# Order of scatters and weight subtractions on GpSimd in a fused graph and mixture-of-experts kernel

## The diff under test

GpSimd's two weight subtractions of a row tile were both issued ahead of that tile's two scatters. Now the first is issued, then the two scatters, then the second. The subtraction itself, its waits and the semaphores are unchanged; it is in a function of its own now.

```diff
+                def weight_low(e, u):
+
+                    pool.wait_ge(w_hi, 4 * e + u + 1)
+                    src = wst[:, u % 2, :] if u < KD else wst[:, u % 2, :].rearrange("p (c d) -> p c d", c=4)
+                    if u < KD:
+                        hi, lo = (w1s[:, bass.ds(e, 1), a, u, :].rearrange("p a h -> p (a h)") for a in range(2))
+                    else:
+                        c = (u - KD) * 4
+                        hi, lo = (w2s[:, bass.ds(e, 1), c:c + 4, a, :].rearrange("p a c d -> p (a c) d")
+                                  for a in range(2))
+                    nc.gpsimd.tensor_tensor(lo, src, hi, ALU.subtract).then_inc(w_lo, 1)
+
                 def body(r, weights):
                     for s in range(2):
                         i = 2 * r + s
-                        for u in ((2 * s, 2 * s + 1) if weights else ()):
-                            e = r - 1
-                            pool.wait_ge(w_hi, 4 * e + u + 1)
...
-                            nc.gpsimd.tensor_tensor(lo, src, hi, ALU.subtract).then_inc(w_lo, 1)
+                        if weights:
+                            weight_low(r - 1, 2 * s)
                         if not (isinstance(i, int) and i < 2):
                             dispatch(i - 2, s)
+                        if weights:
+                            weight_low(r - 1, 2 * s + 1)
```

## What the kernel has to compute

```python
x = x + adj @ (layernorm(x) * W)            # adj 3327 x 3327, x 3327 x 256, f32
z = layernorm(x)
score = z @ Wg + bg                         # 8 experts, each row takes its top 2
weight = softmax(top2(score))
h = relu(z @ W1[e] + b1[e])                 # 256 -> 1024
x = x + sum over the two e of weight * (h @ W2[e] + b2[e])
```

## The kernel as it stood

| | |
|---|---|
| median of 3 runs | 740.78 us (735.71 to 744.05) |
| span of the profiled execution | 734.2 us |
| PE busy | 653.7 us (89%) |
| DVE busy | 503.4 us (69%) |
| ACT busy | 322.8 us (44%) |
| POOL busy | 287.4 us (39%) |
| first scatter of a tile to that of the next, 81.57 to 245.07 (weights staged) | 13.6 us, mean of 12 |
| the same, 281.50 to 329.53 (no weights staged) | 12.0 us, mean of 4 |
| PE busy, 81 to 243 us | 150.69 of 162.00 us |
| PE busy, 262 to 330 us | 67.18 of 68.00 us |

### Profiler output for the unedited kernel

How to read it: one execution, slowest core, us unless ns; L and a number is a source line. 1 busy time by engine, 2 the same in 40 slices (tenths; PEclk the granted TensorE clock), 3 DMA queues, 4 the chain that set the end, 5 groups by cost and what they waited for, 6 DMA issues and landing times. The chain is left out here.

```text
span 734.2 us, 18114 instructions
## 1 busy us (share of the span) xinstructions
PE 653.7 (89%) x4788; PEld 470.8 (64%) x4789; DVE 503.4 (69%) x1517; ACT 322.8 (44%) x599; POOL 287.4 (39%) x363
## 2 busy tenths in 40 slices
PE   1599899999898999999916999999999999999991
PEld 1267566666565667777716777777777777776760
DVE  4957677676676777667662777776777667776771
ACT  3646566665564653333302443343334333443331
POOL 3564354444354441111120244344344434343443
PEclk9889999999999999999967999999999999999997
DMA  8457678677576674646143233332233323332332
GB/s 288 159 179 275 235 243 273 208 271 255 198 260 246 205 279 148 217 156 206 47 156 78 38 69 54 64 72 51 57 72 72 62 46 72 72 68 44 71 43 29
DMA packets 53386, 103.49 MB, mean 141 GB/s; under 512 B 5421, under 2 KB 45675, under 8 KB 50155
## 3 DMA queue, kind: packets, MB, share of 16 engines
q1 hardware_dynamic: 40058, 84.71, 35.3%
q0 software_dynamic: 12064, 17.18, 12.3%
q10 hardware_dynamic: 1232, 1.20, 0.5%
HBM read 80.36 MB, written 22.71 MB: 140 GB/s over the span
## 5 line engine op out<-in xcount | busy, mean ns | idle before, releaser
L794 PE MATMUL acc<-hid,adjT 128*128 128x512 f16 x676 | 233.6, 386 | 9.2 <-POOL hid L483 9.2
L796 PE MATMUL acc<-hid,adjT 128*128 128x256 f16 x676 | 186.8, 276 | 0.0
L1117 PE MATMUL tp<-adj_in,w1s 128*128 128x256 f16 (+1 forms) x1488 | 160.2, 265 | 2.7 <-issue 2.1
L1132 PE MATMUL acc<-w2s,hid 128*128 x456 | 149.9, 379 | 2.2 <-issue 1.2
L1117 PEld LDWEIGHTS tp<-adj_in,w1s 128*128 x1488 | 137.4, 98 | 21.9 <-issue 4.8
L416 ACT ACTIVATE adjT<-tp 128x640 f16<-128x640 f32 (+1 forms) x156 | 97.7, 627 | 89.3 <-PE tp L779 82.0
L653 DVE SCALAR_TENSOR_TENSOR adjT<-tp,adjT 128x640 f16<-128x640 f32 (+1 forms) x156 | 112.9, 729 | 33.3 <-ACT adjT L416 32.3
L779 PE MATMUL tp<-ident,adj_in 128*128 128x128 f32 x676 | 105.4, 284 | 31.5 <-DVE adjT L653 20.0
L980 POOL DMA_INDIRECT out_dram<-adj_in,zi x62 | 96.8, 1560 | 91.4 <-ACT adj_in L932 78.2
L1134 PE MATMUL acc<-w2s,hid 128*128 x456 | 124.3, 273 | 0.0
L779 PEld LDWEIGHTS tp<-ident,adj_in 128*128 128x128 f32 x676 | 79.8, 145 | 59.3 <-DVE adjT L653 29.1
(11 more groups left out here) (132 smaller groups left out, 628.8 us busy)
## 6 DMA issues: line engine op xcount, KB each, us to landing
adj_in<-in_adj_dram SPq DMA_DIRECT2D x24, 1663.5 KB, 9.4
wst<-in_L_ffn_W_dram SPq DMA_DIRECT2D x32, 512.0 KB
adj_in<-x_rows SPq DMA_DIRECT2D x31, 260.0 KB, 3.3
hid<-in_L_ffn_b_dram SPq DMA_DIRECT2D x31, 128.0 KB
out_dram<-xin SPq DMA_DIRECT2D x26, 128.0 KB, 3.5
xin<-in_x_dram SPq DMA_DIRECT2D x25, 128.0 KB
x_rows<-padrow POOLq DMA_DIRECT2D x7, 260.0 KB, 3.9
adj_in<-in_adj_dram SPq DMA_DIRECT2D x1, 1455.6 KB, 8.0
```

What stands on the lines that cost most here:

```text
L794: nc.tensor.matmul(acc[s][:, :, :], adjT[:, g % NBUF, 0, b * P:(b + 1) * P], hid[:, blk, :, :], start=(blk == 0), stop=False, skip_group_c ...
L796: last = nc.tensor.matmul(acc[s][:, 1, :], adjT[:, g % NBUF, 1, b * P:(b + 1) * P], hid[:, blk, 0, :], start=False, stop=(blk == NT - 1), ...
L1117: last = nc.tensor.matmul(h_ps[c // 2][:, c % 2, slots], w, xT[:, s, xv, k, slots], start=(k == 0 and n == 0), stop=(k == KD - 1 and n == 2))
L1132: nc.tensor.matmul(acc[h][:, :, :], hsp[:, s, 0, c, at], w, start=(c == 0), stop=False, skip_group_check=True)
```

## A guess before measuring

The late adjacency load was taken to bound tiles with weights: (12.0 + 18.1) / 2 = 15.0 us a tile, 1.4 us more over 14 to 15 tiles, about 20, taken as 18. Forecast 759 us, 746 to 769 in 8 of 10 cases.

## Timing with the edit

The edit cost 0.64% of the run time.

The changed kernel takes 745.84 us (median of 20 runs, 736.95 to 779.47), the kernel before 736.79 us (20 runs, 734.59 to 744.05). The ratio of the two is 1.0064, with a 95% interval of 1.0039 to 1.0089. That ratio leaves out eight of the changed kernel's 20 runs, those from 751.5 to 779.5 us, which lie over 1.5% above its fastest; by the medians of all runs it is 1.2% slower.

The account below looks back on a forecast made before the run.

Parts of the forecast that it names:

- the adjacency load later, and slower: SyncE's queue: adjacency load goes out 5.8 us later, behind the moved second subtraction and second weight load, against 1.1 us slack.
- DVE's wait for the scatters: DVE, tiles with weights: its 28.0 us wait over 14 tiles goes, as scatters ahead of the adjacency load land sooner.
- the forecast's own mechanism: Weight tiles: the later second subtraction delays the adjacency load by 5.8 us, lengthening each tile; about 20 us, taken as 18.
- a period of 15.0 us, half of 12.0 + 18.1: Weight tiles: 12.0 us body plus 18.1 us until the adjacency load lands, halved because buffers alternate over two tiles.
- the scatters gain little: GpSimd: the first scatter waited for its positions anyway, starting 1.19 us after the subtraction's end.
- The forecast's rival: Adjacency load has more give, scatters stop competing with it: tile about 12.7 us, 727 us; faster by over 1% given 0.07.

## Review

### Why the prediction was wrong

**Outcome.** The change made the kernel 0.64% slower in its quicker runs and 1.2% at the median (736.8 to 745.8 us), where 759 us had been forecast. The forecast added 18 us to 740.8, the median of three runs; 20 runs of the kernel before have their median at 736.8, so some 4 us of the miss are the starting point. The main cause of the loss at the median and of the spread is that GpSimd's moved subtraction, and the next one behind it, meet small DVE instructions and block them. An eight-element instruction of 0.28 us then takes 2.2 us, one of 0.23 us takes 1.0 to 1.4, PE starves for 2.8 us, its granted clock falls to 1.2 GHz for some 3 us in most such tiles, and the row tile takes 16.6 us and not 13.4. With those two instructions reading PSUM in place of SBUF the changed kernel took 739.7 us, and no run above 747 us, against 745.8 us and up to 779.5; the same edit in the kernel before did nothing (738.7 against 737.1 us, 1.0025 with an interval of 0.999 to 1.006).

In the profiled execution of 749.7 us, 15.5 us longer than that of the kernel before, five blocked tiles hold 14.6 us of excess. In a second one, of 742.4 us, one blocked tile holds 3.3 us, and two tiles in which PE waited for late loads hold 6.8. In the quicker runs alone the edit to PSUM made no difference that can be told from noise, so for their 0.64% the block is not shown to be the cause.

**Right: the adjacency load later, and slower.** The forecast said that the second subtraction would start some 6 us later and take the second weight load and the adjacency load behind it with it, 5.8 us later; measured from the first scatter it is 5.6 us (from 0.2 us ahead of it to 5.4 behind). DVE's wait for the scatters, 28.0 us before, vanished, as was said. That the time rose is only in part due to this: with the block taken away by PSUM the kernel was still 0.50% above the kernel before (0.17 to 0.84%), and that is the most that the forecast's own mechanism has on record. The larger part of the loss at the median came from a mechanism that the forecast did not have, so for that part the direction was right by luck.

**Wrong: a period of 15.0 us, half of 12.0 + 18.1.** This is the step that failed. The forecast took a pair of tiles to last as long as the body's own work (12.0 us) and the way from the end of one body to the landing of the next adjacency load (18.1 us), half of it for each tile. The eleven tiles without a block of 2 us took 13.5 us each, and in the kernel before a tile took 13.4. The terms were too large. In a tile of 13.0 us of the changed kernel, from the end of the body's low part (157.46 us) to the positions it is 1.1 us, from there to the adjacency load 6.2, and the load's landing takes 8.9 (median): 16.2 us, not 18.1. And from the first transposes (158.92) to the end of the next body's low part (170.37) it is 11.5 us, not 12.0. (11.5 + 16.2) / 2 is 13.8, near the 13.5 measured, so the form of the sum may stand; no run tests it alone. Two causes of the excess can be read. In the kernel before, the positions came 1.9 us after the body's low part because the very subtraction that the change moves was blocking one of their instructions; moved away, that is given back. The instruction before and after the change:

```profile
145.17 1.44 DVE L741 SCALAR_TENSOR_TENSOR junk<-hot,place 128x8 f32<-128x8 f32 x1
...
158.01 0.17 DVE L744 SCALAR_TENSOR_TENSOR junk<-hot,place 128x8 f32<-128x8 f32 x1
```

That also answers the forecast's "the scatters gain little": they waited for positions which the subtraction itself held up. And the load lands in 8.9 us and not 9.8. What the late load costs in these tiles is thus about what the vanished wait for the scatters gives: PE waits 1.2 to 1.8 us for the adjacency in four of the eleven tiles, which take 13.4 to 14.4 us; the shortest tiles take 13.0.

**Missing: the block.** The forecast costed the subtraction by when it starts and what it releases, and never asked what DVE does during it. The stretched lengths were in the trace of before (1.25 to 1.80 us for the instruction above, whose shortest is 0.15). There the blocks fell mostly on the positions and the normalisation, 12 of them over 0.95 us, 20.3 us of DVE time in all from 60 to 285 us. After the change there are 13 of them, 21.1 us in all, so their sum hardly changed. They fell elsewhere: before, at most one a tile; after, in the long tiles, two in a row, and behind those two PE runs dry. A single block could do that too: in three tiles of the kernel before PE stood still for 2.6 to 2.9 us, behind a normalisation that had waited 3.0 to 3.8 us for the scatters and was then blocked.

**Undersized: a second effect of the late load.** The store of a row tile goes out right behind the late load. SyncE waits for such stores between 60 and 290 us (in total, times, longest), before and in the second trace after:

```profile
SPq L214 <- DMA out_dram<-xin: 2.4, 5, 0.9
SPq L214 <- DMA out_dram<-xin: 44.6, 16, 4.7
```

It holds the next weights with them. In one tile of 17.7 us in the second trace ACT waited 3.9 us for such weights; PE's wait of 1.9 us for the adjacency load and the lower clock are in that tile too, so not all of it came from the store.

**The forecast's rival did not come either.** It said that the adjacency load had more give than it shows and that a tile would fall to about 12.7 us, 727 us in all. The shortest tiles take 13.0 us, and the quickest of the 20 runs 736.95.

**An earlier load is no repair.** With the adjacency load taken out from behind the held weight load the kernel took 774.6 us, every weight tile blocked; with PSUM sources on top 764.1 us, the block moved one instruction on. So lateness of the loads is not what one should repair first here: it seems also to be what keeps the two engines apart.

**Open.** What tips a run from tiles of 16.6 us into tiles of 13.4 (after five tiles in one trace, after one in the other) was not isolated; that a late weight does it is read from the timeline and not tested alone. No run has the loads early and no block at all, so what the late loads cost by themselves is not measured. How the remaining 0.64% of the quicker runs divides between one or two blocked tiles and the late loads is open too.

### What to carry to other kernels

Before an instruction of GpSimd that reads SBUF is moved, look at what DVE runs in the 2 us of its new place: here small instructions with two SBUF inputs, and single-source ones that read SBUF, ended only when GpSimd's ended (2.2 us for 0.28), and the loss is that of whoever waits for DVE. Look for it as a group whose longest is far above its median, and check the ends against GpSimd's. Intervals read in a loop can hold waits and blocks that the change itself removes, as the 1.9 us to the positions did here, which became 1.1; take them out before the interval is used as a term. And when a kernel's runs spread over 40 us, read two traces.

### What the runs showed of the hardware

- A DVE instruction ('hot', which compares a list of eight indices with the expert chosen) on 8 elements per partition took 2.2 us in place of 0.28 while GpSimd subtracted, and one on 2 elements (a cast) 0.97 in place of 0.17 to 0.33. With its tensor in PSUM it kept its 0.28 us, in 17 of 17 tiles. In the terms of the Trainium skill, "SBUF — State Buffer", section "Who interferes with whom", a DVE instruction with at most one SBUF input and outside the two-port modes does not contend; the PSUM run agrees.
- The recorded starts don't tell who holds the other: such an instruction that started 0.04 us ahead of the subtraction in the trace (103.60 against 103.64) was the one held, to the subtraction's end.
- After PE had been idle for 2.8 us at 2.4 GHz, the granted clock fell to 1.2 GHz within 1.5 us, for roughly 3 us, in four tiles of five (a 512-column product took 0.63 and not 0.38 us), and that cost 1.7 us a tile. In the fifth, with 2.79 us of idle time, it did not fall; in another trace it fell as an idle stretch of 1.99 us ended.
